# Six instead of five turned B products, other PSUM banks, exponentials two pairs ahead, and GELUs kept in PSUM

## The diff under test

Pair 2 joins TURNED. The exponentials are issued two pairs ahead instead of one. Stage one's guests and the small products change banks of `psG` (`bt_mm` to bank 0, the output projection to bank 1) and steps: `bt_mm` from step 4 to 1, `back` from 3 to 4, the last sums of a unit spread over steps 0, 1 and 2 of the next, `rounded` from 2 to 3, GpSimd's `split` from 0 to 2, the residual from the end of step 7 to between the two scans of step 0. Stage two drops the ring `gr`: the GELUs are written over their inputs in PSUM, layer 1 has a bank for each pair of column blocks, and VectorE splits two blocks in one instruction.

```diff
-    TURNED = (3, 4, 5, 6, 7)
+    TURNED = (2, 3, 4, 5, 6, 7)
-    SCALED_AT = ((3,), (4,), (), (5,), (6, 7), (), (), ())
+    SCALED_AT = ((2, 3), (4,), (), (5, 6), (7,), (), (), ())
...
# TensorE, unit()
-                            elif g == 0 and not (first and h == 0):
-                                sums(q - 1, h, NP - 3)
-                                sums(q - 1, h, NP - 2)
-                            elif g == 1 and not (first and h == 0):
-                                sums(q - 1, h, NP - 1)
+                            elif not (first and h == 0):
+                                sums(q - 1, h, NP - 3 + g)
...
                             if g == 1 and prep_b:
+                                wait(pe, s_xds, vb + 1)
+                                bt_mm(vb, hb)
                                 wait(pe, s_zs, vb + 1)
                                 guest_before(b, h, 1, first, second, last)
                                 dt_mm(vb, hb)
                             if g == 2 and prep_a:
-                                wait(pe, s_xds, vb + 1)
+                                wait(pe, s_bts, vb + 1)
...
-                            if g == 3 and not (first and h == 0):
+                            if g == 4 and not (first and h == 0):
...
                                 back(q - 1)
...
# ScalarE
+                    def last_in_slot(i):
+                        return RT if i >= RT else i + NA - max(j for j in range(NA) if j % RT == i % RT)
...
-                        wait(act, s_T, k if g == TURNED[0] else k - RT + 1)
+                        wait(act, s_T, k - last_in_slot(TURNED.index(g)) + 1)
...
-                            if g < NP - 1:
-                                decays(q, h, g + 1)
+                            if g < NP - 2:
+                                decays(q, h, g + 2)
                             elif prep_b:
-                                decays(vb, hb, 0)
+                                decays(vb, hb, g + 2 - NP)
...
                             if g == 1 and prep_b:
+                                bt_copy(vb, hb)
                                 softplus(vb, hb)
...
# GpSimd
-                                if g == 0 and prep:
-                                    wait(pool, s_prod, q * NP + 1)
+                                if g == 2 and prep:
+                                    wait(pool, s_prod, q * NP + 3)
                                     split(v, vh)
...
# VectorE
+                        if between is not None:
+                            residual(*between)
                         wait(dve, s_mulB, p + 1)
...
-                                if g == 2 and prep:
+                                if g == 3 and prep:
                                     rounded(q + 1)
...
# stage two
-            ps1 = ps("ps1", [P, 2, 2, BLK])
-            ps2 = ps("ps2", [P, M2, L])
+            ps1 = ps("ps1", [P, M1 // 2, 2, BLK])
+            ps2 = ps("ps2", [P, M2 // 2, 2, BLK])
...
                             if m % 2 == 0:
-                                wait(pe, f_gelu, j * NG + m - 2 if m >= 4 else (j - 1) * NG + m + M1 - 2)
+                                wait(pe, f_gl, (j - 1) * NG2 + m // 2 + 1)
...
-                            wait(act, f_gl, j * NG + m - RG + 1)
-                            act.activation(gr[:, m % RG, :], ps1[:, m // 2 % 2, m % 2, :], ACT.Gelu,
+                            act.activation(ps1[:, m // 2, m % 2, :], ps1[:, m // 2, m % 2, :], ACT.Gelu,
...
+                        for k in range(n // 2):
+                            pair = slice(2 * k, 2 * k + 2)
+                            wait(dve, f_gelu, j * NG + at + 2 * k + 2)
+                            dve.tensor_copy(hi[:, pair, :], src[:, k]).then_inc(f_gh, 1)
+                            wait(dve, f_gh, j * NG2 + at // 2 + k + 1)
+                            dve.tensor_tensor(lo[:, pair, :], src[:, k], hi[:, pair, :], ALU.subtract).then_inc(f_gl, 1)
```

More of the change, by code:

```diff
@@ L475, in bt_mm @@
                         for t in range(TT):
-                            mm = pe.matmul(psG[:, 1, t * NS:(t + 1) * NS], u[:, h % 2, t * P:(t + 1) * P],
+                            mm = pe.matmul(psG[:, 0, t * NS:(t + 1) * NS], u[:, h % 2, t * P:(t + 1) * P],
                                            xp_w[:, h, 0:NS], start=True, stop=True)
@@ L520, in guest @@
                                 wait(pe, s_hT, (b + 1) * DC + 1)
-                            else:
-                                wait(pe, s_zs, b * H + 4)
-                            turn(xn, k, 1, s_t1)
+                            turn(xn, k, 0, s_t1)
                         if h == 1 and not first:
-                            out_mm(2 + k, 0)
+                            out_mm(2 + k, 1)
+                        if h == 2 and k == 0 and not (first or second):
+                            router_mm(b - 2)
                         if h == 3 and not first:
@@ L528, in guest, with guest_left, guest_before @@
                             turn(h2n, k, k, s_t2)
-                    def guest_left(b, h, k, first, last):
-                        if h == 0 and k == 0 and not first:
+                    def guest_left(b, h, bank, first, second, last):
+                        if h == 0 and bank == 1 and not first:
                             wait(pe, s_x2, (b - 1) * 2 + 1)
-                        if h == 1 and k == 0 and not first:
+                        if h == 1 and bank == 0 and not last:
+                            wait(pe, s_hT, (b + 2) * DC)
+                        if h == 1 and bank == 1 and not first:
                             wait(pe, s_x2, b * 2)
-                        if h == 1 and k == 1 and not last:
-                            wait(pe, s_hT, (b + 2) * DC)
+                        if h == 2 and bank == 1 and not (first or second):
+                            wait(pe, s_lg, b - 1)
                         if h == 3 and not first:
-                            wait(pe, s_h2T, (b - 1) * DC + k + 1)
-                    def guest_before(b, h, k, first, second, last):
+                            wait(pe, s_h2T, (b - 1) * DC + bank + 1)
+                    def guest_before(b, h, bank, first, second, last):
                         if h > 0:
-                            guest_left(b, h - 1, k, first, last)
+                            guest_left(b, h - 1, bank, first, second, last)
                         elif not (first or second):
-                            guest_left(b - 1, H - 1, k, False, False)
+                            guest_left(b - 1, H - 1, bank, False, False, False)
                     def unit(b, h, first, second, last):
@@ L563, in unit @@
                                 sums(q, h, g - 3)
-                            elif g == 0 and not (first and h == 0):
-                                sums(q - 1, h, NP - 3)
-                                sums(q - 1, h, NP - 2)
-                            elif g == 1 and not (first and h == 0):
-                                sums(q - 1, h, NP - 1)
[L569 to L574, removed]
+                            elif not (first and h == 0):
+                                sums(q - 1, h, NP - 3 + g)
+                            if g == 0 and prep_b:
+                                wait(pe, s_u, vb + 1)
+                                guest_before(b, h, 0, first, second, last)
+                                xdbl_mm(vb, hb)
                             if g == 1 and prep_b:
+                                wait(pe, s_xds, vb + 1)
+                                bt_mm(vb, hb)
                                 wait(pe, s_zs, vb + 1)
                                 guest_before(b, h, 1, first, second, last)
-                                if h == 0 and not (first or second):
-                                    wait(pe, s_lg, b - 1)
                                 dt_mm(vb, hb)
                             if g == 2 and prep_a:
-                                wait(pe, s_xds, vb + 1)
+                                wait(pe, s_bts, vb + 1)
                                 if h == 2:
@@ L586, in unit @@
                                 xin_mm(va, ha)
-                            if g == 3 and not (first and h == 0):
+                            if g in (3, 4) and prep_a:
+                                conv_mm(va, ha, g - 3)
+                            if g == 4 and not (first and h == 0):
                                 if prep_b:
@@ L592, in unit @@
                                 back(q - 1)
[L593 to L600, removed]
                             if g == 5 and prep_a:
@@ L608, in unit @@
                             if g in (6, 7):
-                                if g == 6 and prep_a:
+                                if prep_a:
                                     wait(pe, s_u, va + 1)
-                                elif g == 6:
-                                    wait(pe, s_xds, vb + 1 if prep_b else vb)
-                                elif prep_a:
```

(75 more changed lines are left out.)

18 lines of the change are left out of this document (8 added, 10 removed).

## The computation

```python
xc = conv(in_proj(h), 4 taps);  x = silu(xc)            # 4 heads of 128 channels
dt_r, Bm, Cm = split(x_proj(x))                         # 16 states per head
delta = softplus(dt_proj(dt_r) + dt_b)
for t in range(L):                                      # the scan
    s = s * exp(delta_t * A) + (delta_t * u_t) * B_t
    y_t = sum_n s * C_t
y = (y + x * Dskip) * silu(z);  x = x + ga * out_proj(y)
...
h = gelu(x @ W1[e] + b1[e]);  h = gelu(h @ W2[e] + b2[e])
y = h @ W3[e] + b3[e]                                   # e: argmax of the router
```

## Where the time went without the edit

| what | us |
| --- | --- |
| median of 3 runs (1642.75 to 1647.83) | 1643.08 |
| the profiled execution | 1646.84 |
| its span | 1645.1 |
| TensorE busy | 1374.7 (84%) |
| VectorE busy | 1252.1 (76%) |
| GpSimd busy | 1065.3 (65%) |
| ScalarE busy | 951.2 (58%) |

### Its profile

The page is one execution under the profiler, slowest core; times in us unless marked ns, Lnnn a source line. Parts: engine busy times, 40 slices in busy tenths (PEclk is TensorE's granted clock), DMA queues, the critical chain, the costliest instruction groups (busy, mean ns, idle before and its releaser), DMA issues. The chain is left out here.

```text
span 1645.1 us, 29537 instructions
## 1 busy us (share of the span) xinstructions
PE 1374.7 (84%) x8894; PEld 1133.4 (69%) x8894; DVE 1252.1 (76%) x1813; ACT 951.2 (58%) x1963; POOL 1065.3 (65%) x776
## 2 busy tenths in 40 slices
PE   4688898888888897898798888865389998899996
PEld 2366676666666675576566666654289998899996
DVE  2398988898888888898889788992776557755566
ACT  2587877777777787687777777740241224322231
POOL 3388787887877888878778787781363334533343
PEclk8799999899899999899989989985599999999998
DMA  3233433524353354353352534431551116211141
GB/s 96 117 142 146 164 154 129 195 115 180 117 193 128 122 186 154 130 186 122 128 206 103 179 123 175 148 122 46 177 162 44 51 58 191 56 51 51 52 134 28
DMA packets 56188, 208.32 MB, mean 127 GB/s; under 512 B 8983, under 2 KB 33047, under 8 KB 47792
## 3 DMA queue, kind: packets, MB, share of 16 engines
q1 hardware_dynamic: 48880, 187.01, 31.2%
q0 software_dynamic: 7232, 20.46, 4.6%
HBM read 189.58 MB, written 18.91 MB: 127 GB/s over the span
## 5 line engine op out<-in xcount | busy, mean ns | idle before, releaser
L863 POOL TENSOR_TENSOR sc<-st,cbc 128x1024 f32<-128x1024 f32 x256 | 610.6, 2393 | 190.3 <-DVE st L1025 164.0
L1022 DVE TENSOR_TENSOR_SCAN st<-dA,psB 128x512 f32<-128x512 f32 x256 | 311.0, 1215 | 65.4 <-ACT dA L738 52.0
L738 ACT ACTIVATE dA<-delta,a_neg 128x512 f32<-128x512 f32 x512 | 337.4, 717 | 12.1 <-issue 8.2
L1025 DVE TENSOR_TENSOR_SCAN st<-dA,psB 128x512 f32<-128x512 f32 x256 | 305.7, 1194 | 0.0
L491 PE MATMUL psY<-ident,sc 128*128 128x128 f32 x2048 | 270.3, 279 | 28.1 <-POOL sc L863 28.1
L491 PEld LDWEIGHTS psY<-ident,sc 128*128 128x128 f32 x2048 | 241.0, 144 | 43.6 <-POOL sc L863 31.8
L463 PE MATMUL psB<-bch,sel 128*128 128x512 f32 x352 | 168.6, 524 | 114.2 <-DVE st L1025 113.9
L463 PEld LDWEIGHTS psB<-bch,sel 128*128 128x128 f32 x352 | 65.5, 201 | 208.5 <-DVE st L1025 171.2
L1385 PE MATMUL ps<-g1h,w2h 128*128 128x256 f32 x640 | 181.8, 284 | 0.0
L1387 PE MATMUL ps<-g1h,w2l 128*128 128x256 f32 x640 | 180.1, 281 | 0.0
L1386 PE MATMUL ps<-g1l,w2h 128*128 128x256 f32 x640 | 180.0, 281 | 0.0
(11 more groups left out here) (196 smaller groups left out, 2971.4 us busy)
## 6 DMA issues: line engine op xcount, KB each, us to landing
cbc<-c_rows SPq DMA_DIRECT2D x64, 2048.0 KB, 7.3
stage<-in_w SPq DMA_DIRECT2D x30, 512.0 KB, 7.4
stage<-in_w SPq DMA_DIRECT2D x6, 1024.0 KB, 5.7
xa<-in_x_in SPq DMA_DIRECT2D x8, 512.0 KB, 7.2
xr<-in_x_in SPq DMA_DIRECT2D x8, 512.0 KB, 5.8
mbc<-mod_rows SPq DMA_DIRECT2D x8, 512.0 KB, 6.5
x_gb_rows<-x2b SPq DMA_DIRECT2D x8, 512.0 KB, 9.3
x_gb_rows<-mbc SPq DMA_DIRECT2D x8, 512.0 KB, 10.1
```

The lines of the kernel that those rows point to most:

```text
L738: act.activation(dA[:, g % RA, i, :], delta[:, h % 2, :], ACT.Exp, scale=a_neg[:, h, n:n + 1]).then_inc(s_dA, 1)
L863: pool.tensor_tensor(sc[:, g % RP], st[:, g % RS], cbc[:, g // (NP // 2), 2 * g % NP:2 * g % NP + 2, :], ALU.mult).then_inc(s_prod, 1)
L1022: dve.tensor_tensor_scan(out=st[:, g % RS, 1, :], data0=dA[:, g % RA, 1, :], data1=psB[:, g % 2, 1, :], initial=0.0, op0=ALU.mult, op1=ALU ...
L1025: dve.tensor_tensor_scan(out=st[:, g % RS, 0, :], data0=dA[:, g % RA, 0, :], data1=psB[:, g % 2, 0, :], initial=0.0, op0=ALU.mult, op1=ALU ...
```

## Expected

VectorE was taken as narrowly the busiest engine in stage one, TensorE as the bound in stage two. Stage one's 91 us, cut to 65 to 70 for new waits, plus stage two's 20 gave 1555 us, range 1515 to 1605.

## Timing with the edit

The edit saved 6.4% of the run time.

The changed kernel takes 1539.76 us (median of 4 runs, 1534.54 to 1544.21), the kernel before 1645.45 us beside it: ratio 0.9357, 95% interval 0.9321 to 0.9393. The profiled execution took 1534.54 us, its span is 1532.8 us.

The account below looks back on a forecast made before the run.

Parts of the forecast that it names:

- three terms for stage one: Stage one, VectorE's path: exponentials issued earlier, shorter multiplication, later rounding; together 2.85 us a unit, or 91 us in 32 units.
- lead: Stage one: exponentials issued two pairs ahead take away most of VectorE's wait for them, 1.53 us a unit.
- pair 2: Stage one: VectorE's multiplication for this pair shrinks from 1213 to 679 ns, saving 0.53 us a unit.
- roundings: Stage one: VectorE, rounding one step later, finds its softplus input done; most of 0.79 us a unit goes.
- the forecast's way to the slower side: Stage one: ScalarE delivers pair 2's product or the copies late; 4 us a unit net loss, about 1670 us; slower overall 0.07.
- New waits: Stage one: TensorE and GpSimd have little slack at 30 us a unit; a fifth to a third of the gain lost.
- In stage two the wait of 24.7 us: Stage two: TensorE's layer 1 waits for a GELU buffer; that wait loses its cause, counted as 20 us.
- The cause was the banks: Stage two: a bank for each pair removes the cause of layer 1's 24.7 us wait.

## Afterwards

### Why the total was right and its parts were not

The time fell from 1645.45 to 1539.76 us; 1555 was forecast, 65 to 70 us from stage one and 20 from stage two. It came to 71.6 us in stage one (1611.38 us with stage two's half alone, 1539.76 with everything) and 36.1 us in stage two. The main causes, by runs that undid or isolated a part: in stage two, GELUs kept in PSUM and split in pairs, 36.1 us; in stage one the new steps and banks, 59.7 us by themselves (1551.70 us with these and stage two's half). The longer lead and the sixth pair together add the last 11.9 us. Among the single steps that were put back in the finished kernel, VectorE's residuals weigh most: 40.8 us (1580.56 us).

That the total came within 16 us was luck. The forecast's three terms for stage one, lead, pair 2 and roundings, were 91 us together, and they were worth far less: lead and pair 11.9 us on top of the new steps, or, each undone alone in the finished kernel, 38.7, 3.1 and 2.6 us. What filled the gap were moves that had no term, and stage two, which was put too low.

- *The longer lead for the exponentials takes away most of 1.53 us a unit, 49 us.* This step failed. The wait did go (52.2 to 0.2 us), but by itself the lead gave 13.1 us (1598.26 against 1611.38 us), since VectorE then waited longer for the projection (29.3 to 51.5 us) and the softplus (22.6 to 34.1 us): the engines wait for each other in a ring, and most of a wait that is taken away moves on to the next meeting that isn't ready. Beside the new steps it gave 8.8 us (1551.70 to 1542.87, five pairs). The step took a wait's length for its price.
- *Rounding a step later is worth most of 0.79 us a unit, 25 us.* Failed in the same way: with the rounding put back alone the kernel lost 2.6 us (1542.38 us), which is within the scatter, though 15 us of the wait returned.
- *Pair 2's shorter multiplication saves 0.53 us a unit, 17 us.* The size was right by instruction (1212 to 680 ns) and the saving was not: with five pairs the changed kernel takes 1542.87 us, the same. VectorE's work in stage one did fall, from 916.0 us with five pairs to 901.7 with six, but its waits for `du` (the input of that multiplication, from GpSimd) and for the last sums grew nearly as much, from 32.5 to 45.2 us. With the exponentials only one pair ahead the sixth pair costs 26.8 us (1578.45 against 1551.70 us): VectorE then waits 60.4 us for exponentials instead of 37.1, and 37.6 instead of 2.4 for the last sums. That is close to the forecast's way to the slower side, where ScalarE delivers late, though there pair 2's own product was to be the late one; it is the longer lead that shuts it. The lead's worth is therefore 38.7 us with six pairs and 8.8 with five.
- *What was not counted.* The residuals (VectorE's scaling of the output projection and its sum with the input) had no term in the sum, though VectorE waited 28.2 us for the projection before. With the longer lead alone that wait grew to 51.5 us; with the residuals put back in the finished kernel it was 59.4 us, and the kernel lost 40.8. VectorE stood at a unit's end, for a projection that TensorE makes last in that step, and while VectorE stands no scan is made for GpSimd and TensorE to work on. Behind the first scan of the next unit the projection is nearly always ready (6.4 us of waits in 14 residuals). How the 59.7 us, measured at the old lead, divide among the residuals, the other moves and the banks was not run and stays open. One of the moves, the last sums spread over three steps, seems to cost time: with them put back the kernel took 1531.39 us, 8.4 us less than the changed kernel.
- *New waits eat a fifth to a third of stage one's gain.* Right in kind: 43 us of waits for `du` and the last sums are new (45.2 against 1.9 before). What they ate from was not the gain that had been counted.
- *The slower way, every engine waiting 4 us a unit more than it gains, gives about 1670 us.* The sum is wrong as it is worded: 4 us in 32 units are 128 us, and with stage two's 20 off that is some 1750 us; 1670 belongs to about 1.5 us a unit. The idle time of a unit before, put at 4.5 us, is 4.8 us by the row that it was read from.
- *In stage two the wait of 24.7 us has no cause left; I count 20.* The mechanism was right, a size was off: all of it went, and 12.0 us more, because TensorE's matmuls ran slower after the stalls, six in all. The matmul behind a wait of 5.27 us took 0.58 us and those after it 0.41, where the usual one takes 0.28; the granted clock was 0.50 from that matmul on to 1240 us and 1.00 before the stall, and 0.96 on the mean of stage two before against 0.99 after. The Trainium skill, "TensorE: Matmul & The Clock Gate", section "What's actually happening", names two levels, 1.2 and 2.4 GHz, the lower one for an engine that has idled; the trace agrees, with 0.50 of the full clock behind those 5.27 us.
- *The cause was the banks: with one for each pair of column blocks layer 1 need not wait.* The room is the smaller part of it. Lengthening the old ring of GELU buffers from 4 to 12 gave 10.9 us (1636.55 against 1647.49 us), and layer 3 then waited 14.6 us for the same splits. The other 25.2 us belong to reading from PSUM and to splitting two blocks in one instruction; no run parts these two. The trace speaks for the place: from SBUF a cast of 256 elements took 2.47 us while GpSimd subtracted, 0.29 otherwise; from PSUM 512 elements take 0.69 us beside the same work. Half as many instructions from SBUF might also have stood behind GpSimd half as often; that was not tried. The Trainium skill, "SBUF — State Buffer", section "Who interferes with whom", says that a cast in a two-port mode, or a VectorE instruction with two SBUF inputs, is shut out for a whole GpSimd instruction that reads SBUF, and one with at most one SBUF input outside those modes is not; this trace agrees with both halves (2.47 and 2.46 us, against 0.69), though it does not show in which mode a cast ran.

### What to carry to other kernels

The length of a named wait in a loop of engines that feed each other is no price: 52 us of waits went and gave 13, 15 us came back and cost 3, and one meeting put back cost 41 although the same wait, before the lead was lengthened, was 28 us long in all. Ask for each wait what the engine meets next if it is gone, and look first at meetings where an engine stands at the end of a step for another's last instruction; moved behind the first scan of its next step, the meeting was almost free (6.4 us in 14). Where VectorE must split or copy while GpSimd runs two-input work, let it read from PSUM. And a stall of TensorE is worth more than its length: 24.8 us of idle time took 12.0 us of slower matmuls with them.

### What the runs showed of the hardware that I had not expected

- VectorE's SBUF-to-SBUF work takes turns with GpSimd's, one instruction each: 2.47, 2.46 and 2.42 us for splits that take 0.29 to 0.43 us alone, beside subtractions of 2.4 us. In stage one the two instructions of a batch on 1024 elements of two SBUF tiles (`h2n` and `mbc`) have means of 2136 and 1197 ns before and of 3373 and 1889 ns after, beside GpSimd's products of 2.37 us: 13.4 us more in 14 instructions. Most of that goes with the new steps and not with pair 2: with five pairs the means are 2700 and 2004 ns.
- VectorE's scans, with one input in SBUF and one in PSUM, show none of it: 1215 ns before and 1211 after for the first of a pair, and between 1201 and 1222 ns in all 256 of either kernel.
- ScalarE writes a GELU over its input in PSUM in 444 ns, and took 471 ns into SBUF.
